# A two-layer decoder on one core: attentions set closer together, a recurrence's last product on VectorE, and a table load moved

## The chip, the cores and the metric

The kernel runs on one core of one Trainium2 chip. The time is the device time of one execution in microseconds. Five engines run their own instruction streams and meet only at semaphores: TensorE (PE; its weight loads are PEld), VectorE (DVE), ScalarE (ACT), GpSimd (POOL) and SyncE (SP, which issues the DMAs). TensorE writes to PSUM, of which the kernel uses six banks of 128 x 512 as a ring and two (ACC) for the values of the cross attentions.

## The reference

```python
x = x + attn0(layernorm(x))            # 16 heads of 8
x = x + cross0(layernorm(x), ctx)      # 8 heads of 64, 512 context tokens
x = x + mixer(layernorm(x))            # 16 heads of 8; tokens in two classes by a similarity
x = x + delta(layernorm(x))            # recurrence over 256 tokens, gated output
x = x + cross1(layernorm(x), ctx)      # 16 heads of 64, 512 context tokens
x = x + ffn(layernorm(x))              # ternary weights, gelu, layernorm
```

Here x is 2 batches of 256 tokens of 128 features in float32, ctx is 2 x 512 x 96. The cross attentions are softmax(q k^T / 8) v for each head, projected back to 128 features. The recurrence is, for each head with an 8 x 8 state,

```python
state = state * (1.0 - bb * kk) + bb * (vt[..., :, None] * kt[..., None, :])
out_t = jnp.einsum('bhij,bhj->bhi', state, qt)
```

The kernel must return the sum of all in float32.

## The kernel before

All work is cut into jobs, named (kind, phase, batch b, unit u, i). `schedule()` writes one list of them, the plan, and each engine walks this same list and issues its own part of every job (lines 712, 1030, 1260, 561). So the order of the plan is the order on each engine; a job that waits on an engine holds all later jobs of that engine. There is no planner of costs: the order is written by hand.

**Order within attentions.** `attentions()` (line 83) lays the units of several attentions on a line of steps. Unit k has its base step s = 2k + late, where `late` is the fourth number of its part; the third, `start`, says from which step on its preparations may come. A unit of a cross attention (two heads) has: Q and Q2, the queries in two half-precision parts, at s - 8 or later; M0 and M1 (`maxima`, line 621), scores of which VectorE takes the row maxima (L1274), at s - 5 and s - 4 or later; "turn", a transpose of the maxima (L613) that ScalarE copies with a minus sign to `negm` (L1056), at s - 3 or later; S0 and S1 (`scores`, line 644), the transposed scores, 12 matmuls (L662) and then two (L669) that subtract the maxima from `negm`, at s and s + 1, each of which ScalarE exponentiates into `Pc` (L1045); PV0 and PV1, eight matmuls each with the values (L697), at s + 1 and s + 2; den, the sums (GpSimd adds exponentials, L556 to L559; TensorE sums over the tokens, L740; ScalarE takes the logarithm and the exponential of its negative, L1068 and L1069), at s + 3; norm, on VectorE (L1289 to L1291), at s + 4. Within a step the kinds are sorted by `WITHIN` (line 80): turn, S, div, norm, mask, V, K, Q, prep, M, ... PV, dT, den; other jobs follow at the step's end.

**Three such lines.** `one` holds the two batches of attn0 and of cross0, `two` the mixer's, `three` those of cross1. `place_in` puts other jobs (keys, values, layer norms, tails) at given steps. Between `two` and `three` stands a plain list, `ends`, with the first batch's recurrence.

**PSUM.** Jobs take one or two banks of the ring in plan order (line 249). A job that needs two where fewer are left before the end of the ring starts again at bank 0. TensorE waits in `take` (line 605) until the bank's last holder has been read.

**The recurrence.** For each of the jobs sp 0 to 3 of a batch (four heads each): TensorE spreads keys, values and queries (L928); VectorE multiplies (L1444, twice); ScalarE copies the queries (L1167) and adds 1 to the decay (L1170); VectorE scans (L1455, twice, into `d_st`); GpSimd multiplies the states by the queries (L583) and counts `d_prod`. The next scan waits for the last product, since it overwrites `d_st`. In batch 0 job oT (L943) transposes the four products into one sum as they come. The layer norm before it is in three jobs: ln (VectorE statistics; ScalarE root, L1026), ln2 (VectorE scales, L1245), xt (TensorE transposes, ScalarE copies). Job dn2 scales the keys and queries of a batch (VectorE, L1424 to L1429), dt transposes them.

**Fillers.** `WARM` (line 223) says how many matmuls with no result (`keep_busy`, L709) go ahead of a job: 12 before dt of batch 1, 4 before the first ff2.

**The end.** ff1 (Gelu on ScalarE, L1202), fT (transposes, ScalarE copies, L1205), fs (VectorE statistics), fr (ScalarE loads the table set with logarithm and exponential at its start, L1207, then L1209 and L1210), ff2 (the last matmuls, L1006; VectorE, L1511, and the output DMA).

Of the kernel before, what the change touches and what calls it, by code (L numbers as in the profile page):

```python
# [12 lines left out]
ALU = mybir.AluOpType  # L13
# [57 lines left out]
def job(kind, ph="", b=0, u=0, i=0):  # L71
    return kind, ph, b, u, i
# [89 lines left out]
def schedule():  # L162
    a0, x0, f0, y1 = "attn0", "cross0", "mixer", "cross1"

    (K0, K0_), (K1, K1_) = ([[[job("K", n, b, u), job("K2", n, b, u)] for u in range(PHASES[n].U)] for b in range(B)]
                            for n in (x0, y1))
    V0, V1 = [[job("V", x0, 0, i)] for i in range(4)], [[job("V", y1, 0, i)] for i in range(8)]

    def norm(n, b):
        return [[j] for j in norm_jobs(n, b)]  # L170

    one = attentions((a0, 0, -9, 0), (a0, 1, -3, 0), (x0, 0, 14, 2), (x0, 1, 22, 2))
    (ln, ln2, xt), (ln_, ln2_, xt_) = norm(0, 0), norm(0, 1)
    head = ln + ln2 + xt + ln_ + [job("kq", a0, 0)]
    place_in(one, {-8: ln2_, -7: xt_, -4: [job("kq", a0, 1)], -2: [job("vs", a0, 0)], -1: [job("vs", a0, 1)], 0: [job("ctx")]})
    (ln, ln2, xt), (ln_, ln2_, xt_) = norm(1, 0), norm(1, 1)
    mln, mln2, mxt = norm(2, 0)
    zT, out = small_tail(a0, 0)  # L180
    zT_, out_ = small_tail(a0, 1)
    qt, kq, sim, simT, vs = mixer_front(0)[3:]
    place_in(one, {
        2: K0[0], 3: K0_[0], 4: K0[1], 5: K0_[1], 6: K0[2], 7: K0_[2], 8: K0[3], 10: [zT], 11: [out] + ln + V0[0], 12: ln2 + V0[1] + K0_[3], 13: xt + V0[2],
        18: [zT_], 19: [out_] + ln_ + V0[3], 20: ln2_, 21: xt_,
        29: cross_tail(x0, 0) + mln, 30: mln2, 31: mxt, 32: [qt, sim], 33: [kq], 34: [vs], 35: [simT]})

    tern = [job("tern", i=i) for i in range(2)]

    ln, ln2, xt = norm(2, 1)  # L190
    qt, kq, sim, simT, vs = mixer_front(1)[3:]
    classes = V1[0] + cross_tail(x0, 1) + ln + [job("gsum")] + V1[1] + V1[2] + ln2 + xt + [qt, sim, kq, vs, job("tg")] + K1[0] + K1_[0] + [simT, job("cls", f0)] + V1[3] + tern

    two = attentions((f0, 0, -9, 0), (f0, 1, -4, 0))
    qx, rs, rt, rv = registers(0)
    qx_, rs_, rt_, rv_ = registers(1)
    (ln, ln2, xt), (ln_, ln2_, xt_), (ln4, ln24, xt4) = norm(3, 0), norm(3, 1), norm(4, 0)
    zT, out = small_tail(f0, 0)
    zT_, out_ = small_tail(f0, 1)
    dp, dg, dn, dn2, dt, s0, s1, s2, s3, oT, dl, dl2, yT, dout = delta(0)[3:]  # L200
    dp_, dg_, dn_, dn2_ = delta(1)[3:7]
    place_in(two, {
        -8: V1[4], -7: K1[1], -6: K1_[1], -5: K1[2], -4: K1_[2], -3: K1[3], -2: K1_[3], 1: [qx], 3: [rs], 7: [rt], 10: [rv], 11: [zT, qx_], 12: [out, rs_] + ln, 13: ln2 + V1[5], 14: xt,
        15: [dp, rt_], 16: [dn, dn2, dg], 18: [dt]})
    ends = [rv_, s0] + V1[6] + [zT_, s1, out_] + V1[7] + [s2] + ln_ + [s3] + K1[4] + K1_[4] + [oT] + ln2_ + [dl] + xt_ + K1[5][:1] + K1_[5][:1] \
        + [dl2, yT, dp_] + K1[5][1:] + K1_[5][1:] + [dout] + ln4 + K1[6][:1] + K1_[6][:1] + ln24 + xt4 + [dn_] + K1[6][1:] + K1_[6][1:] + [dn2_]
    three = attentions((y1, 0, -9, 0), (y1, 1, 13, 2))
    dt, s0, s1, s2, s3, oT, dl, dl2, yT, dout = delta(1)[7:]
    (ln, ln2, xt), (ln_, ln2_, xt_) = norm(4, 1), norm(5, 0)
    (ln5, ln25, xt5) = norm(5, 1)  # L210
    (h0, h0_), (h1, h1_), (t0, t0_), (t1, t1_) = (hidden(k, b) for k in ("ff1", "fT") for b in range(2))
    place_in(three, {
        -8: [dg_], -6: K1[7], -5: K1_[7] + [dt], -4: [s0], -2: [s1], 0: [s2], 2: [s3], 4: [oT], 5: [dl], 6: [dl2],
        8: [yT], 9: [dout], 10: ln, 11: ln2, 12: xt,
        14: [job("tt")], 16: [job("tt", i=1)], 20: cross_tail(y1, 0) + ln_ + [job("bt")], 21: ln2_, 22: xt_, 23: [job("bc")],
        25: [job("fx")]})
    end = cross_tail(y1, 1) + ln5 + h0 + ln25 + xt5 + h0_ + h1 + t0 + h1_ + [job("fs")] + t0_ + [job("fx", b=1), job("fs", b=1)] \
        + t1 + t1_ + [job("fr")] + [j for b in range(2) for js in hidden("ff2", b) for j in js]
    return head + line(one) + classes + line(two) + ends + line(three) + end
# [5 lines left out]
    job("prep", "mixer", 0, 0): 14,  # L225
    job("turn", "mixer", 0, 0): 4, job("turn", "mixer", 0, 1): 4, job("turn", "mixer", 0, 2): 4,
    job("rt", "mixer", 0): 6, job("dt", "", 0): 16, job("oT"): 6, job("yT", "", 0): 8, job("xt", "", 0, 4): 8,
    job("dt", "", 1): 12, job("sp", "", 1, 1): 5,
    job("xt", "", 1, 5): 8, job("fT", "", 1): 3, job("ff2"): 4,
}  # L230


# [12 lines left out]
def decoder(nc, g, cf, ch, out):  # L245
# [45 lines left out]
    with ExitStack() as ctx:  # L291
# [139 lines left out]
        def after(engine, kind, name="", b=0, u=0, i=0):  # L431

            first, n, _ = banks[kind, name, b, u, i]
            engine.wait_ge(sem(f"bank_free{first}"), n)

        def tiles(b):
            return range(2 * b, 2 * b + 2)

# [79 lines left out]
        def _(pool):  # L518
# [42 lines left out]
            for j in plan:  # L561
# [14 lines left out]
                elif kind == "sp":  # L576
# [3 lines left out]
                    q_ = d_q[u % 2]  # L580
                    if u == 0 and b == 1:
                        after(pool, "oT")
                    alone(v.tensor_tensor(d_terms[u], d_st, q_, ALU.mult), "d_prod")  # L583

                    if b == 1 and u > 0:
# [16 lines left out]
        def _(pe):  # L602
# [109 lines left out]
            for j in plan:  # L712
# [218 lines left out]
                elif kind == "oT":  # L931
# [3 lines left out]
                        dst = take(j)  # L935
                        last = turn_tokens(dst[:, 0, :], lambda t: d_terms[0][:, t * P:(t + 1) * P])
                    for m in range(4 if b == 0 else 0):
                        pe.wait_ge(sem("d_prod"), m + 1)
                        if m == 0:
                            dst = take(j)  # L940
                        for e in range(2):
                            for t in range(2):
                                last = mm(dst[:, 0, t * P:(t + 1) * P], d_terms[m][:, e * S + t * P:e * S + (t + 1) * P], ident,  # L943
                                          start=(m == 0 and e == 0 and t == 0), stop=(m == 3 and e == 1 and t == 1))
# [65 lines left out]
        def _(act):  # L1010
# [19 lines left out]
            for j in plan:  # L1030
# [128 lines left out]
                elif kind == "sp":  # L1159
# [3 lines left out]

                        act.wait_ge(sem("d_tokens"), b + 1)
                    if n >= 3:
                        act.wait_ge(sem("d_prod"), n - 2)
                    A(d_q[u % 2], src[:, 1, :], ACT.Identity)\  # L1167
                        .then_inc(sem("d_qcopy"), 1)
                    act.wait_ge(sem("d_kk"), n)
# [28 lines left out]
                elif kind == "ff1":  # L1198
                    src = arrived(j)
                    if b == 0:  # L1200
                        after(act, "dout", "", 1)
                    A(hb[b][:, i, :], src[:, 0, :], ACT.Gelu).then_inc(freed(j), 1)  # L1202
                elif kind == "fT":
                    src = arrived(j)
                    A(hT[b][:, i, :], src[:, 0, :], ACT.Identity).then_inc(freed(j), 1)  # L1205
                elif kind == "fr":
                    nc.scalar.preload_act_table_set(LN_EXP)  # L1207
                    act.wait_ge(sem("h_var"), 2)
                    then(A(rt1[:, 7, :], rt2[:, 7, :], ACT.Ln))  # L1209
                    A(rstd[:, 7, :], rt1[:, 7, :], ACT.Exp, scale=-0.5).then_inc(sem("h_rstd"), 1)  # L1210
# [2 lines left out]
        def _(dve):  # L1213
# [46 lines left out]
            for j in plan:  # L1260
# [175 lines left out]
                elif kind == "sp":  # L1436
# [12 lines left out]
                    after(dve, *j)  # L1449
                    dve.wait_ge(sem("d_decay"), n)  # L1450
                    if n >= 2:
                        dve.wait_ge(sem("d_prod"), n - 1)
                    for e in range(2):
                        t = slice(e * S, (e + 1) * S)
                        v.tensor_tensor_scan(d_st[:, t], d_kkv[:, e * S:(e + 1) * S], d_kkv[:, 512 + e * S:512 + (e + 1) * S],  # L1455
                                             0.0, ALU.mult, ALU.add).then_inc(sem("d_scan"), 1)
                    dve.wait_ge(sem("d_scan"), 2 * n)
                elif kind == "dl":
                    after(dve, "oT", "", b)
                    variance(6, b, lambda t: d_otok[:, t, :], "d_var")  # L1460
# [89 lines left out]
```

## Time and profile before

| | us |
|---|---|
| median of 3 runs (lowest, highest) | 418.48 (418.44, 419.53) |
| the profiled execution | 419.58 |
| its span | 417.8 |
| TensorE busy in it | 357.5 (86%) |
| VectorE, ScalarE, GpSimd busy | 268.6, 210.2, 120.3 |
| mean granted clock of TensorE | 0.996 |

A line of the timeline reads: start in us from the span's start, duration in us, engine, line of the program, operation, what it writes <- what it reads, shape, count; in brackets the time that the engine stood idle before it and what ended that. Lines of several instructions (x2, x8) give the time over all of them. Matmuls are pipelined, so their durations overlap by some 0.1 to 0.2 us with the next line. "<-issue" is idle time for which the profile names no releaser.

### The profile page before, as it was taken

How to read it: one execution, taken by the hardware profiler on the slowest of the kernel's cores; microseconds unless marked ns; L12 is line 12 of the kernel's file. 1: busy time of each engine (PE TensorE's matmuls, PEld its weight loads, DVE VectorE, ACT ScalarE, POOL GpSimd, SP SyncE). 2: the span in 40 equal slices, each digit the busy share in tenths (PEclk: the TensorE clock that was granted, in tenths of full speed). 3: DMA queues.
4: the chain of work that ended last, by engine and by line, in shares of the span. 5: the costliest groups of instructions: out<-in, count | busy, mean ns of one | idle time of the engine just before them, and what ended most of it. 6: DMA issues, size and time to landing. Idle time of an engine off the chain costs nothing. (4 is left out here: it accounts for less than half of the span.)

```text
span 417.8 us, 7484 instructions
## 1 busy us (share of the span) xinstructions
PE 357.5 (86%) x2813; PEld 205.2 (49%) x2813; DVE 268.6 (64%) x591; ACT 210.2 (50%) x371; POOL 120.3 (29%) x113
## 2 busy tenths in 40 slices
PE   7677689798988989788798997877878999899986
PEld 3443344344554644454465665344444556455555
DVE  6855643666546576776644677969986483867345
ACT  3365467455535454346547543534555663555544
POOL 4000000146454017000000321214866635447500
PEclk9999999999999999999999999999999999999999
DMA  7800000010000000000010000000000000000000
GB/s 194 223 2 1 2 1 2 0 52 2 0 2 2 0 2 1 0 4 1 2 48 6 2 0 2 0 0 2 1 2 2 2 0 2 2 0 3 1 2 25
DMA packets 9688, 6.16 MB, mean 15 GB/s; under 512 B 3755, under 2 KB 8758, under 8 KB 9654
## 3 DMA queue, kind: packets, MB, share of 16 engines
q1 hardware_dynamic: 9654, 5.69, 5.3%
q8 instruction: 23, 0.38, 0.4%
q14 instruction: 11, 0.09, 0.1%
HBM read 5.39 MB, written 0.26 MB: 14 GB/s over the span
## 5 line engine op out<-in xcount | busy, mean ns | idle before, releaser
L1274 DVE TENSOR_REDUCE mxw<-PS 128x2 f32<-128x1024 f32 x48 | 58.5, 1221 | 23.3 <-PE PS L641 23.0
L1045 ACT ACTIVATE Pc<-PS 128x1024 f32<-128x1024 f32 x48 | 49.1, 1022 | 22.5 <-PE PS L669 21.3
L556 POOL TENSOR_TENSOR Psum<-Pc 128x512 f32<-128x512 f32 x24 | 31.0, 1291 | 96.6 <-ACT Pc L1045 95.8
L1271 DVE TENSOR_REDUCE mx<-PS 128x4 f32<-128x1024 f32 x32 | 39.0, 1224 | 21.2 <-PE PS L634 21.2
L697 PE MATMUL ACC<-Pc,V 128*64 128x256 f32 x384 | 52.0, 392 | 0.0
L558 POOL TENSOR_TENSOR Psum<-Psum,Pc 128x512 f32<-128x512 f32 x22 | 27.9, 1267 | 38.6 <-ACT Pc L1045 38.2
L1045 ACT ACTIVATE Ps<-PS 128x1024 f32<-128x1024 f32 x32 | 32.7, 1021 | 11.4 <-PE PS L653 10.6
L697 PEld LDWEIGHTS ACC<-Pc,V 128*64 128x64 f32 x384 | 23.4, 136 | 23.6 <-issue 15.2
L709 PE MATMUL PS<-ones_h 128*128 128x512 f16 x114 | 29.4, 404 | 1.9 <-POOL ones_h L527 1.0
L559 POOL TENSOR_TENSOR Psum<-Psum,Pc 128x512 f32<-128x512 f32 x22 | 28.0, 1272 | 1.7
L662 PE MATMUL PS<-Qhl,Khl_a 64*128 64x256 f16 x384 | 26.5, 271 | 1.0 <-DVE scratch L1444 0.5
L653 PE MATMUL PS<-Qm,small_kv 128*128 128x512 f16 x64 | 19.3, 382 | 7.7 <-DVE Khl_a L1324 4.5
L570 POOL TENSOR_TENSOR mid<-mid 128x256 f32<-128x256 f32 x2 | 1.7, 852 | 81.6 <-ACT mid L1150 81.6
L807 PE MATMUL PS<-ctxT,wk_c 96*128 96x512 f32 x48 | 23.6, 596 | 1.4 <-DVE Khl_a L1324 1.4
L1289 DVE TENSOR_TENSOR Zs<-ACC,Zs 128x256 f32<-128x256 f32 x24 | 10.1, 422 | 22.0 <-ACT Zs L1069 21.9
L815 PE MATMUL PS<-wv_c,ctxT 96*128 96x512 f32 x48 | 22.9, 604 | 0.4 <-DVE gam L1480 0.3
L613 PE MATMUL PS<-cst,mxw 128*128 128x128 f32 x48 | 9.9, 288 | 15.5 <-issue 10.9
L634 PE MATMUL PS<-small_kv,Qm 128*128 128x256 f16 x128 | 19.4, 277 | 3.1 <-DVE Khl_a L1324 1.1
L1317 DVE TENSOR_SCALAR Qm<-small_kv,cst 128x256 f16<-128x256 f16 x64 | 14.7, 293 | 10.9 <-PE PS L653 7.8
L662 PEld LDWEIGHTS PS<-Qhl,Khl_a 64*128 64x128 f16 x384 | 16.3, 94 | 9.5 <-issue 6.6
L709 PEld LDWEIGHTS PS<-ones_h 128*128 128x128 f16 x114 | 11.3, 103 | 17.0 <-issue 5.5
L634 PEld LDWEIGHTS PS<-small_kv,Qm 128*128 128x128 f16 x128 | 11.7, 99 | 15.8 <-issue 7.9
(288 smaller groups left out, 683.5 us busy)
## 6 DMA issues: line engine op xcount, KB each, us to landing
Qm<-mrow SPq DMA_DIRECT2D x64, 0.5 KB, 1.7
wq_c<-in_c_Wq_dram SPq DMA_DIRECT2D x1, 512.0 KB, 5.8
spread<-in_c_Wo_dram SPq DMA_DIRECT2D x1, 512.0 KB
Pc<-in_ctx_dram SPq DMA_DIRECT2D x1, 384.0 KB, 4.8
wk_c<-in_c_Wk_dram SPq DMA_DIRECT2D x1, 384.0 KB, 6.7
wv_c<-in_c_Wv_dram SPq DMA_DIRECT2D x1, 384.0 KB, 8.1
csth<-in_const_dram SPq DMA_DIRECT2D x1, 320.0 KB, 5.2
x<-in_x_dram SPq DMA_DIRECT2D x2, 128.0 KB, 2.3
```

The source lines that it names most:

```text
L556: alone(v.tensor_tensor(t, p[:, :, 0, :], p[:, :, 1, :], ALU.add), "sums_done")
L558: alone(v.tensor_tensor(t, t, p[:, :, 0, :], ALU.add), "sums_done")
L559: alone(v.tensor_tensor(t, t, p[:, :, 1, :], ALU.add), "sums_done")
L634: last = mm(dst[:, e, t * S:(t + 1) * S], Qm[:, rank[True, name, b, u] % 4, 2 * i + e, t * P:(t + 1) * P], KQ[:, 0, u, cols(b)], start=Tru ...
L662: mm(dst[:, e, k * S:(k + 1) * S], keys(name, kp, u)[r, kt], q[r, qp, :], start=(n == 0 and k == 0), stop=False)
L697: last = mm(ACC[64 * e:64 * e + 64, c % 2, 0:S], V[:, b * 4 + kt, (2 * u + e) * 64:(2 * u + e + 1) * 64], Pc[:, 2 * (c % 2) + i, (2 * e + ...
L709: mm(dst[:, 0, :], ones_h[:], ones_h[:].unsqueeze(1).to_broadcast([P, 4, P]), start=True, stop=True)
L807: mm(dst[:, 0, :], wk2[name][:, u * P:(u + 1) * P], ctxT[:, b * SC:(b + 1) * SC], start=True, stop=True).then_inc(sem("ring"), 1)
L815: last = mm(dst[:, h, :], ctxT[:, t * P:(t + 1) * P], wv2[name][:, part * 512:(part + 1) * 512], start=True, stop=True)
L1045: e = A(to, src.rearrange("p a c -> p (a c)"), ACT.Exp, scale=PHASES[name].scale)
L1271: last = v.tensor_reduce(to, src.rearrange("p e (t s) -> p e t s", t=2), AX, ALU.max)
L1274: last = v.tensor_reduce(to, src, AX, ALU.max)
```

## The change

In `schedule()`: both batches of cross0 have `late` 1 instead of 2. The second batch of cross1 has `late` 0 instead of 2. In `ends` the last group of the first batch's recurrence (s3) stands ahead of the second batch's ln instead of behind it. The second batch's dn2 leaves the end of `ends` and stands at step -7 of `three`, behind Q, Q2 and dg of that attention. `WARM` has 4 fillers before the second batch's dt instead of 12, and none before ff2.

On the engines: the product of group 3 of batch 0 is made by VectorE right behind its scan, and counted in a semaphore of its own, `d_last`; GpSimd leaves it out; who waited for `d_prod` goes through `made`. ScalarE's load of the table set with logarithm and exponential moves from job fr to right behind the last Gelu.

```diff
-    one = attentions((a0, 0, -9, 0), (a0, 1, -3, 0), (x0, 0, 14, 2), (x0, 1, 22, 2))
+    one = attentions((a0, 0, -9, 0), (a0, 1, -3, 0), (x0, 0, 14, 1), (x0, 1, 22, 1))
...
-    ends = [rv_, s0] + V1[6] + [zT_, s1, out_] + V1[7] + [s2] + ln_ + [s3] + K1[4] + K1_[4] + [oT] + ln2_ + [dl] + xt_ + K1[5][:1] + K1_[5][:1] \
-        + [dl2, yT, dp_] + K1[5][1:] + K1_[5][1:] + [dout] + ln4 + K1[6][:1] + K1_[6][:1] + ln24 + xt4 + [dn_] + K1[6][1:] + K1_[6][1:] + [dn2_]
-    three = attentions((y1, 0, -9, 0), (y1, 1, 13, 2))
+    ends = [rv_, s0] + V1[6] + [zT_, s1, out_] + V1[7] + [s2, s3] + ln_ + K1[4] + K1_[4] + [oT] + ln2_ + [dl] + xt_ + K1[5][:1] + K1_[5][:1] \
+        + [dl2, yT, dp_] + K1[5][1:] + K1_[5][1:] + [dout] + ln4 + K1[6][:1] + K1_[6][:1] + ln24 + xt4 + [dn_] + K1[6][1:] + K1_[6][1:]
+    three = attentions((y1, 0, -9, 0), (y1, 1, 13, 0))
...
-        -8: [dg_], -6: K1[7], -5: K1_[7] + [dt], -4: [s0], -2: [s1], 0: [s2], 2: [s3], 4: [oT], 5: [dl], 6: [dl2],
+        -8: [dg_], -7: [dn2_], -6: K1[7], -5: K1_[7] + [dt], -4: [s0], -2: [s1], 0: [s2], 2: [s3], 4: [oT], 5: [dl], 6: [dl2],
...
-    job("dt", "", 1): 12, job("sp", "", 1, 1): 5,
-    job("xt", "", 1, 5): 8, job("fT", "", 1): 3, job("ff2"): 4,
+    job("dt", "", 1): 4, job("sp", "", 1, 1): 5,
+    job("xt", "", 1, 5): 8, job("fT", "", 1): 3,
...
+        def made(engine, n):
+
+            if n == 4:
+                engine.wait_ge(sem("d_last"), 1)
+            else:
+                engine.wait_ge(sem("d_prod"), n - (n > 4))
...
                         after(pool, "oT")
+                    if b == 0 and u == 3:
+
+                        continue
                     alone(v.tensor_tensor(d_terms[u], d_st, q_, ALU.mult), "d_prod")
...
-                        pe.wait_ge(sem("d_prod"), m + 1)
+                        made(pe, m + 1)
...
-                        act.wait_ge(sem("d_prod"), n - 2)
+                        made(act, n - 2)
...
                     A(hb[b][:, i, :], src[:, 0, :], ACT.Gelu).then_inc(freed(j), 1)
+                    if b == 1 and i == 1:
+                        nc.scalar.preload_act_table_set(LN_EXP)
...
                 elif kind == "fr":
-                    nc.scalar.preload_act_table_set(LN_EXP)
                     act.wait_ge(sem("h_var"), 2)
...
-                        dve.wait_ge(sem("d_prod"), n - 1)
+                        made(dve, n - 1)
...
                     dve.wait_ge(sem("d_scan"), 2 * n)
+                    if b == 0 and u == 3:
+                        v.tensor_tensor(d_terms[3], d_st, d_q[1], ALU.mult).then_inc(sem("d_last"), 1)
```

## Rows read from the trace of the kernel before

**Rows 1.** The page: busy time, share and instructions of each engine.

```profile
PE 357.5 (86%) x2813; PEld 205.2 (49%) x2813; DVE 268.6 (64%) x591; ACT 210.2 (50%) x371; POOL 120.3 (29%) x113
```

**Rows 2.** Waits of TensorE, 85 to 141 us: total, times, longest.

```profile
PE PS L613 <- issue: 5.6, 5, 1.6
...
PE PS L613 <- DVE mxw L1274: 0.4, 1, 0.4
```

**Rows 3.** Timeline, TensorE and VectorE, first cross attention.

```profile
97.34 0.41 PE L613 MATMUL PS<-cst,mxw 128*128 128x128 f32 x2 [0.35 <-issue]
...
104.08 0.41 PE L613 MATMUL PS<-cst,mxw 128*128 128x128 f32 x2 [1.49 <-issue]
...
101.30 0.42 DVE L1289 TENSOR_TENSOR Zs<-ACC,Zs 128x256 f32<-128x256 f32 x1 [1.09 <-ACT Zs L1069]
...
102.77 1.21 DVE L1274 TENSOR_REDUCE mxw<-PS 128x2 f32<-128x1024 f32 x1
```

**Rows 4.** Timeline, second batch of the second cross attention.

```profile
379.20 0.44 PE L613 MATMUL PS<-cst,mxw 128*128 128x128 f32 x2
...
380.05 0.37 ACT L1056 ACTIVATE negm<-PS 128x256 f16<-128x256 f32 x1
...
380.23 0.38 PE L669 MATMUL PS<-negm,one_row 64*128 64x512 f16 x2
...
384.77 0.44 PE L613 MATMUL PS<-cst,mxw 128*128 128x128 f32 x2
```

**Rows 5.** Timeline, TensorE, start of the first cross attention.

```profile
81.80 0.41 PE L613 MATMUL PS<-cst,mxw 128*128 128x128 f32 x2 [1.00 <-DVE mxw L1274]
```

**Rows 6.** Waits of TensorE, 338 to 396 us.

```profile
PE PS L641 <- DVE mxw L1274: 1.5, 1, 1.5
...
PE PS L613 <- issue: 1.1, 2, 0.8
```

**Rows 7.** Timeline, second batch's dt: fillers, and VectorE's wait.

```profile
269.96 2.75 PE L709 MATMUL PS<-ones_h 128*128 128x512 f16 x12 [0.20 <-DVE small_kv L1324]
...
274.81 0.69 DVE L1434 TENSOR_TENSOR scratch<-PS,scratch 128x512 f16<-128x512 f32 x1 [3.19 <-PE PS L641]
```

**Rows 8.** Timeline, first recurrence's end, and a VectorE product of 128 x 512.

```profile
246.99 1.27 POOL L583 TENSOR_TENSOR scratch<-scratch 128x512 f32<-128x512 f32 x1 [3.55 <-DVE scratch L1455]
...
249.66 1.07 ACT L1098 ACTIVATE small_kv<-PS 128x512 f16<-128x512 f32 x2
...
250.00 1.27 DVE L1455 TENSOR_TENSOR_SCAN scratch<-scratch 128x256 f32<-128x256 f32 x2
...
252.72 1.16 PE L943 MATMUL PS<-cst,scratch 128*128 128x128 f32 x8 [2.12 <-POOL scratch L583]
...
253.77 0.44 PE L613 MATMUL PS<-cst,xn 128*128 128x128 f32 x2
...
257.97 0.44 PE L613 MATMUL PS<-cst,wo_c 128*128 128x128 f32 x2 [0.32 <-DVE wo_c L1468]
...
267.46 0.69 DVE L1428 TENSOR_TENSOR scratch<-scratch,kqn 128x512 f32<-128x512 f32 x1
```

**Rows 9.** Timeline, ScalarE, the end.

```profile
407.78 0.60 ACT L1202 ACTIVATE scratch<-PS 128x512 f32<-128x512 f32 x1
...
409.20 1.09 ACT L1205 ACTIVATE scratch<-PS 128x512 f32<-128x512 f32 x2 [0.32 <-PE PS L998]
...
410.31 1.28 ACT L1207 ACT_TABLE_LOAD   x1
...
411.60 0.20 ACT L1209 ACTIVATE rt<-rt 128x4 f32<-128x4 f32 x1
```

**Rows 10.** Windows: length, busy PE, PEld, DVE, ACT, POOL, granted clock, DMA, GB/s.

```profile
16.00:18.00 2.00, 1.03 (x10) 0.80 (x7) 2.00 (x6) 0.50 (x2) 0.00 (x0) 1.00 1.21 317
...
20.00:24.00 4.00, 3.75 (x19) 2.39 (x16) 1.44 (x2) 2.26 (x3) 0.00 (x0) 0.65 0.01 1
...
266.00:276.00 10.00, 7.65 (x40) 4.04 (x39) 6.67 (x13) 4.50 (x10) 2.37 (x3) 1.00 0.00 0
```

## The prediction

> **What bounds the kernel now.** I read the page first: TensorE is busy for 86% of the span, VectorE for 64%, ScalarE and GpSimd for less [rows 1]. So TensorE sets the pace, and time can only come from the places where it stands still or does idle work. Then the waits of TensorE in the stretch of the first cross attention (85 to 141 us), and there one kind of stall stands out: the transpose of the maxima (the "turn", L613) waits 5.6 us "for issue" in five places and 0.4 us for VectorE in a sixth [rows 2]. "Issue" hides the true releaser; the timeline shows it. Two turns stand 6.74 us apart, at 97.34 and 104.08, and the second follows 1.49 us of standstill [rows 3]. On VectorE the reduction that this turn needs starts only at 102.77 and ends at 103.98, 0.10 before the turn, although its matmul had ended about a microsecond earlier; ahead of it in VectorE's order stands the normalisation of an earlier unit, which waits until 101.30 for ScalarE's reciprocal [rows 3]. The order is at fault here, no engine is full. In the second half of the second cross attention the same work goes without this stall: the turns at 379.20 and 384.77 are 5.57 apart [rows 4], and there the normalisation comes before both reductions, not between them.
>
> **Part 1, the first cross attention (late 2 to 1).** Both batches of it move one step closer to the preceding work. A unit's turn now falls into the same step as its first score block, right ahead of it, and VectorE's order becomes normalisation, first reduction, second reduction: the order of rows 4. Behind the second reduction's matmul TensorE has 0.9 us of values and 0.5 of sums to do, as long as the 1.2 us reduction with its handover, so the turn does not wait. Removed: the 5.6 + 0.4 = 6.0 us of [rows 2], and the 1.0 us before the turn of unit 1 [rows 5], 7.0 together.
> Added: the score block ends with two matmuls that read the negated maxima, which ScalarE copies out of the turn. When the turn stands right ahead, that copy is on the path. Its price comes from [rows 4]: turn at 379.20, 12 score matmuls behind it, the two last at 380.23; ScalarE, which had a logarithm and an exponential of the sums ahead of the copy, copies from 380.05 to 380.42. Add some 0.06 to hand over, and the two would start at 380.48: 0.25 us of waiting. Seven units pay it (unit 0 has nothing ahead on ScalarE): 1.75. In two of them the root of a layer norm waits on ScalarE ahead of the exponential that is ahead of the copy, 0.15 more each: 0.3. At the start, where little stands between the first unit's two score blocks, the second needs a bank that the first's exponential (1.02 us) has to leave: 0.75. Removed less added: 7.0 - 2.8 = 4.2 us gained. Bounds: all stalls go and the copies hide, 7.0; or each copy also waits behind a 1.02 us exponential, 7 x 1.27 + 1.05, which is 2.9 lost. I take 4.2, since rows 4 show the exponential over before the logarithm starts.
>
> **Part 2, the second cross attention's second batch (late 2 to 0).** Its order within a step is already that of rows 4, so little is to be won. TensorE waits 1.1 us at two turns and 1.5 at one maxima matmul [rows 6], with scattered waits for banks 2.8. With score blocks standing two steps earlier the first wait is filled, and the 1.5 shrinks to about 0.3, as a block of scores now goes ahead of that matmul. Against it seven copies at 0.25 (the eighth is covered by the bias job's matmuls): 1.75. Gain 2.8 - 0.3 - 1.75 = 0.7. Bounds: 2.8 gained, 7 x 1.27 - 2.8 = 6.1 lost; nearest again the row with the copy, so 0.7.
>
> **Part 3, eight fewer filler matmuls ahead of the second recurrence's transposes, and its key scaling moved behind a query job.** Twelve fillers run from 269.96 for 2.75 us, a pitch of 0.22, and the transposes follow at once; VectorE stands idle for 3.19 us until their result arrives at 274.81 [rows 7]. Eight fewer are 8 x 0.215 = 1.7 us. The moved scaling (dn2, some 1.9 us on VectorE) lets the query's difference go first, so the first maxima matmul no longer waits for it; the fillers still start at about 269.9, since their bank is held by a key job that VectorE finishes at the same time as before, and the scaled keys are ready by about 269.3. Nothing eats the 1.7: the chain of spreads, scans and products to 300 us is one of waits and moves forward whole. Bounds: 0 (the clock falls, below) to 1.75.
>
> **Part 4, the first recurrence's last group.** s3 passes the other batch's norm, and its product goes from GpSimd to VectorE. TensorE stands for 2.12 us at 252.72 for GpSimd's last product [rows 8]. After: VectorE ends the third scan before 246.99, when GpSimd takes it up, and goes straight to the multiplications of s3. The last scan needs GpSimd's third product, 246.99 to 248.26, so it starts at about 248.35 and not at 250.00, and takes 1.27; the product at VectorE's 0.69 [rows 8] ends at 250.4. The transposing matmuls lose their wait. But the norm's statistics, about 1.0 us of four short operations, now come behind that and end at 251.4, and on ScalarE the norm's root stands ahead of the key copies, which ran from 249.66 [rows 8]. They now start at about 251.8, VectorE's key differences end at 253.7, the normalised tokens at 254.8, and TensorE, which took them at 253.77 [rows 8], takes them 1.1 later. Behind them come 1.8 us of keys and eight fillers, then the transposes at 257.97, which had waited 0.32 for VectorE [rows 8]. Of the 1.1 this leaves 0.7 lost. This part moves a wait from the product to the norm and costs 0.7. Bounds: the whole 2.12 gained, 1.1 lost; the ordered copies say loss.
>
> **Part 5, the tail.** The table load (1.28 us at 410.31) stands between the last copy and the logarithm at 411.60 [rows 9]. It moves behind the last Gelu, which ends at 408.38: load to 409.68, then three copies at a pitch of 0.49 (two took 1.09, one 0.60), to 411.25, and the logarithm there: 0.35 gained. The last output matmuls, without four fillers, start 0.7 earlier and stay ahead of VectorE. Bounds: 0 (the copies are late by more) to 1.28.
> The Trainium skill speaks against this move: its page "ScalarE: Activation LUTs" (What ACT_TABLE_LOAD costs) gives a load of about 1.28 us and a drain of about 1.38 besides for every switch. By it the three copies would start at about 411.1 and this part would lose 1.0. The trace has the 1.28 and no drain: the logarithm starts 0.01 after the load [rows 9], so I go by the trace.
>
> **The sum.** 4.2 + 0.7 + 1.7 - 0.7 + 0.35 = 6.25 us. The profiled execution took 419.58 us for a span of 417.8 (1.8 lie around it) and becomes 413.3; it lies 1.1 above the median of the runs, 418.48, which becomes **412.2**.
>
> **The rivals.**
> (a) The freed time is caught by the next limit: roots, exponentials and key or query copies on ScalarE, in its fixed order, end last where VectorE did. For it: part 4, where just that happens. Against it: rows 4 run at 5.57 with the same load. Part 1 gives 2.0, part 2 nothing, the rest as forecast, 1.35: 3.35 gained, 415.1. Chance 0.2.
> (b) The clock of TensorE falls after part 3. It did once: granted 0.65 in 20 to 24 us, so partly at the lower of its levels, 1.2 instead of 2.4 GHz, after TensorE had worked 1.03 of the 2 us from 16 [rows 10]. In 266 to 276 it was busy for 7.65 of 10 us at full clock [rows 10]; without eight fillers it is busy for some 5.9 of 8.3. Price from that row: 4 x 0.35 = 1.4, and as much again if the stretch is longer: 2 lost of the 6.25, 414.2. Chance 0.1.
> (c) Slower: the hand-over from turn to scores. Each of 14 units holds TensorE until ScalarE has copied. Without this cost the change gains 6.25 + 14 x 0.25 = 9.75, so it decides from 0.70 us a unit. Were the copy to find an exponential of 1.02 ahead of it, the wait would be 1.0 or more: 14 - 9.75 = 4.2 lost, 422.7. For it: ScalarE serves strictly in order, and the order has turn and exponentials side by side. Against it: the 0.25 of rows 4. Chance 0.1.
> (d) Better: the copies hide behind the score matmuls and the recurrence keeps some of its 2.12: 3.5 gained on top, 408.7. Chance 0.1.
>
> **How the numbers follow.** Forecast 0.5; the rivals 0.2, 0.1, 0.1, 0.1. A difference of 0.3% (1.3 us) is what a measurement of this kernel can tell. The forecast, (b), (d) and nearly all of (a) lie beyond it on the fast side: 0.87; a mild (c) or a strong (a) ends within it: 0.04; slower 0.09. The range leaves out (c) and the far end of (d): 407.5 to 417.0. The likeliest case alone spans 410 to 414.
>
> **What would show it.** Right: in the first cross attention TensorE's turns are about 5.5 apart (6.4 with a query job), no turn waits, and the two matmuls L669 behind the twelve wait 0.2 to 0.4 for ScalarE's copy; the stretch is 4 to 5 shorter. The second recurrence's transposes come 1.7 earlier relative to the first maxima matmul. In the first recurrence the wait for GpSimd is gone and TensorE's next wait, for the normalised tokens, takes its place, with the following job no earlier. Three copies lie between the table load and the logarithm at the end. Wrong: turns still more than 6 apart without other jobs, L669 waiting 0.7 or more, a granted clock under 1 after 266 us, or a first recurrence that ends earlier by 1 us or more.

## The result, and the profile after

The kernel after takes 418.05 us (median of 20 runs, 415.3 to 420.77), the kernel before in the same rounds 419.61 (20 runs, 418.44 to 421.31): ratio 0.9966, 95% interval [0.9949, 0.9982]. That is 1.6 us faster where 6.25 were forecast. (The forecast of 412.2 started from a median of 418.48 over three runs; over twenty it is 419.61, so of the 5.85 us between 412.2 and 418.05, 1.1 lie in the starting point, and the other 4.7 are gain that didn't come.) The profiled execution of after took 418.87 us with a span of 417.1, 0.7 under that of before. Lines of after stand 10 or 11 higher: L613 is L623, L669 is L679, L1274 is L1285.

Where did the time go? The page alone would mislead: TensorE looks busier than before [rows 1], although it has eight fillers fewer before dt and four fewer before ff2.

```profile
PE 362.0 (87%) x2801; PEld 207.2 (50%) x2801; DVE 270.1 (65%) x592; ACT 209.3 (50%) x371; POOL 118.9 (29%) x112
```

I followed landmarks, instructions of TensorE that both kernels have. The waits in the first cross attention (85 to 137 us) show what became of the 6.0 us of [rows 2]:

```profile
PE PS L623 <- DVE xn L1256: 0.7, 2, 0.4
PE PS L651 <- DVE mxw L1285: 0.2, 1, 0.2
PE ACC L707 <- issue: 0.2, 1, 0.2
```

No turn waits; what is left are short waits for other things. The timeline of the same stretch (start, us, engine, line) has the turns 5.5 apart where [rows 3] had 6.74:

```profile
99.29 0.44 PE L623 MATMUL PS<-cst,mxw 128*128 128x128 f32 x2
99.66 0.83 PE L672 MATMUL PS<-Qhl,Khl_a 64*128 64x256 f16 x12
100.57 0.39 PE L679 MATMUL PS<-negm,one_row 64*128 64x512 f16 x2
...
104.81 0.44 PE L623 MATMUL PS<-cst,mxw 128*128 128x128 f32 x2
```

In before the twelve score matmuls of [rows 4] start here, 0.66 us ahead of the two at 380.23:

```profile
379.57 0.83 PE L662 MATMUL PS<-Qhl,small_kv 64*128 64x256 f16 x12
```

In after it is 0.91 us from the twelve to the two that read the negated maxima: the hand-over costs 0.25. The list of waits doesn't show it; it counts as busy time of TensorE. The first matmul behind this stretch (L870 before, L880 after) comes at 136.99 in place of 140.66, 3.67 earlier. Of these little reaches the end; the next fence has the places. It is the timeline of TensorE from 251 to 275 us:

```profile
251.11 0.44 PE L623 MATMUL PS<-cst,xn 128*128 128x128 f32 x2 [3.17 <-DVE xn L1256]
251.39 2.71 PE L817 MATMUL PS<-ctxT,wk_c 96*128 96x512 f32 x4
253.90 2.79 PE L719 MATMUL PS<-ones_h 128*128 128x512 f16 x8
256.52 0.38 PE L623 MATMUL PS<-cst,wo_c 128*128 128x128 f32 x2
...
268.85 1.39 PE L719 MATMUL PS<-ones_h 128*128 128x512 f16 x4 [1.96 <-DVE small_kv L1335]
270.04 1.91 PE L623 MATMUL PS<-cst,scratch 128*128 128x128 f32 x8
271.75 1.54 PE L833 MATMUL PS<-xnT,wq_c 128*128 128x256 f32 x4
```

GpSimd's wait is gone, and a longer one for the normalised tokens, 3.17 us, stands in its place. The tokens come at 251.11 against 253.77 [rows 8]: the lead is down from 3.67 to 2.66, so part 4 cost 1.0 up to here. Then the same four key matmuls and eight fillers take 2.71 and 2.79 us, in before 1.88 and 1.89. They are the same work, so it is the clock. At 256.52, against 257.97, the lead is 1.45. At the fillers of dt it is 1.11 (268.85 against 269.96 in [rows 7]), and eight transposes that took 1.04 take 1.91. The windows of TensorE (length, busy, granted clock, DMA share, GB/s) say so directly:

```profile
246.00:250.00 4.00, 1.94 (x17) 1.00 0.00 0
250.00:254.00 4.00, 2.89 (x7) 0.79 0.01 2
254.00:258.00 4.00, 4.00 (x23) 0.79 0.00 0
258.00:262.00 4.00, 4.00 (x22) 1.00 0.02 4
...
266.00:270.00 4.00, 2.04 (x8) 0.92 0.00 0
270.00:274.00 4.00, 3.61 (x15) 0.65 0.00 0
...
308.00:312.00 4.00, 3.01 (x26) 0.79 0.00 0
312.00:316.00 4.00, 4.00 (x34) 0.78 0.00 0
```

In before all of these windows stand at 1.00. Three times TensorE had waited (3.17, 1.96 and 2.13 us long), and then part of the time was granted at the lower level, 1.2 instead of 2.4 GHz. The first wait is part 4's. The second comes with the moved scaling: before waits 1.27 and then 0.20 there, and `p3_scaling` below 1.95 at once. The third, of 2.13 us, stands in before too (at 310.61), there with the full clock behind it. Behind it the lead over before is 0.5.

What each slow stretch cost in this execution can be read off the same jobs in a profile that has the full clock there. From the tokens' transposes to the next four key matmuls it is 7.87 us, in `a_fill_xt` (below) 6.18: 1.7. From the fillers of dt to the spreads (L938, in before L928) it is 5.16, in `p3_dt_dn2` 3.96: 1.2. From the turn at 308.99 to the next turn it is 7.86, in before 6.74: 1.1. A fourth stretch, at 0.57 in 20 to 24 us, cost 0.9 by the same reading against `p1_cross0`; the profile of before has that one too [rows 10], at 1.1.

Next the tail, ScalarE's timeline, against [rows 9]:

```profile
408.15 1.28 ACT L1214 ACT_TABLE_LOAD   x1
409.44 1.57 ACT L1217 ACTIVATE scratch<-PS 128x512 f32<-128x512 f32 x3
410.89 0.22 ACT L1220 ACTIVATE rt<-rt 128x4 f32<-128x4 f32 x1
```

The load takes 1.28 us and the next copy starts 0.01 behind it. The Trainium skill's page "ScalarE: Activation LUTs" (What ACT_TABLE_LOAD costs) adds a drain of about 1.38 us; here too the trace has none.

### The profile page after: what moved, and what is told of

Its sections match the earlier page's. It is cut to its first block and busy times, and to the rows that moved or that the text cites. A ratio compares the mean times of both kernels' runs of the same rounds, so it can differ in the third digit from the quotient of the medians.

```text
span 417.1 us, 7448 instructions
## 1 busy us (share of the span) xinstructions
PE 362.0 (87%) x2801; PEld 207.2 (50%) x2801; DVE 270.1 (65%) x592; ACT 209.3 (50%) x371; POOL 118.9 (29%) x112
## 5 line engine op out<-in xcount | busy, mean ns | idle before, releaser
L1285 DVE TENSOR_REDUCE mxw<-PS 128x2 f32<-128x1024 f32 x48 | 58.5, 1221 | 24.0 <-PE PS L651 23.7
L707 PE MATMUL ACC<-Pc,V 128*64 128x256 f32 x384 | 52.9, 397 | 0.2 <-issue 0.2
L719 PE MATMUL PS<-ones_h 128*128 128x512 f16 x102 | 28.2, 424 | 3.6 <-DVE small_kv L1335 2.0
L1036 ACT ACTIVATE rt<-rt 128x2 f32<-128x2 f32 x14 | 2.8, 203 | 34.7 <-DVE rt L1245 34.7
L1078 ACT ACTIVATE Zs<-ACC 128x256 f32<-128x256 f32 x24 | 9.2, 383 | 21.3 <-PE ACC L750 18.3
```

Source lines behind the costliest of these rows:

```text
L707: last = mm(ACC[64 * e:64 * e + 64, c % 2, 0:S], V[:, b * 4 + kt, (2 * u + e) * 64:(2 * u + e + 1) * 64], Pc[:, 2 * (c % 2) + i, (2 * e + ...
L719: mm(dst[:, 0, :], ones_h[:], ones_h[:].unsqueeze(1).to_broadcast([P, 4, P]), start=True, stop=True)
L1285: last = v.tensor_reduce(to, src, AX, ALU.max)
```

## How the runs are read: time against granted clock

The times of one kernel's executions fall in steps, and each execution gives its mean granted clock. The 102 runs of before that went with the experiments: 38 at 1.0 average 418.56 us, 36 at 0.996 419.62, 14 at 0.992 420.83, 6 at 0.988 421.32; the other eight stand at 0.990 and 0.994, between these. The first two steps are 1.1 and 1.2 us, the third 0.5. In the profile of before, at 0.996, the one slow stretch is that of 20 to 24 us, and it cost 1.1. The 20 runs of after: one at 0.996 (415.3), three at 0.991 to 0.992 (416.3), eight at 0.985 to 0.988 (417.8 to 418.1), eight at 0.980 to 0.984 (418.8 to 420.8), none at 1.0. At an equal mean clock after is 4.3 us faster (0.996), 4.5 (0.992) and 3.5 (0.988). Two numbers therefore describe each experiment: its time at equal clock, which is what the order of the work gives, and its median, which has in it how often the clock falls. An equal mean doesn't prove equal places: what a slow stretch costs depends on what stands in it. Part 4 alone, below, is 1.8 us slower than before at an equal 0.988, and with the full clock 0.34 slower.

## The experiments

Theory: the order of the work gives about what was forecast, and where TensorE waits longer, the granted clock takes it back. Rival: the next limit in the schedule catches the gain, whatever the clock.

**Parts alone.** `p1_cross0` is the kernel before with this edit only (both batches; the expectation names one):

```diff
-(x0, 0, 14, 2), (x0, 1, 22, 2)
+(x0, 0, 14, 1), (x0, 1, 22, 1)
```

> The kernel before with part 1 alone: the second batch of the first layer's cross attention turns its products one head later in place of two. Theory (the order gives what it promises, and TensorE's granted clock takes it back in the stretches where TensorE now waits more, 246 to 320 us): this part leaves the fillers of that stretch alone, so most of the 3.7 us that the kernel after has won at simT (140.66 to 136.99) reaches the end: 3.0 to 3.7 us under the kernel before of the same rounds, ratio 0.991 to 0.993, granted clock at least 0.99. Rival (the schedule behind it catches the gain whatever the clock does): simT stands near 137.0, and the end is under 1.5 us sooner, ratio above 0.9965, with a wait behind 140 us longer by the difference at full clock.

Measured 415.51 us against 418.95, ratio 0.992 [0.9896, 0.9945]. Three of six runs are at clock 1.0 and average 414.85, 3.7 under before at 1.0. Forecast were 4.2. The rival falls: nothing later in the schedule catches this gain.

`p2_cross1` has `(y1, 1, 13, 0)` in place of `(y1, 1, 13, 2)`.

> The kernel before with part 2 alone: the second batch of the second layer's cross attention turns its products at once. In the kernel after this stretch lost 0.25 us where 0.7 was forecast as gained. Theory (each turn costs TensorE a hand-over of 0.25 us and the 1.49 us wait for VectorE's sums stays): 0.0 to 0.5 us slower, ratio 1.000 to 1.001. Rival (the loss there was the clock's): 0.5 to 0.7 us faster, ratio 0.9985.

Measured 420.36 against 418.95, ratio 1.0018 [0.9999, 1.0036]; at clock 1.0 418.72 (4 runs), 0.16 slower. The whole list of TensorE's waits from 338 to 396 us:

```profile
PE PS L641 <- DVE mxw L1274: 1.5, 1, 1.5
```

Of [rows 6] the 1.1 at the turns went, the 1.5 did not. The jobs around it show why. In before the score block at 361.96 already stands ahead of the maxima matmul at 364.48, and VectorE starts the reduction that this matmul waits for at 363.12, behind the three operations of a normalisation (L1289 to L1291). Here the order is the same on both engines, 2.9 later: score block 364.82, reduction 366.00, matmul 367.36. By the forecast's own terms that makes 2.8 - 1.5 - 1.75 = 0.45 lost.

`p3_dt_dn2` is part 3; `p3_fillers` and `p3_scaling` are its halves:

```diff
-job("dt", "", 1): 12,
+job("dt", "", 1): 4,
```
```diff
-... + K1_[6][1:]                 -8: [dg_], -7: [dn2_], -6 ...
+... + K1_[6][1:] + [dn2_]        -8: [dg_], -6 ...
```

> The kernel before with part 3 alone: 4 fillers in place of 12 before the dt transposes, and dn2 asked for earlier. Clock theory: TensorE stands still where eight fillers ran, the granted clock falls below 0.95 somewhere in 266 to 320 us in most runs, and the time is between 0.5 us faster and 2 us slower, ratio 0.999 to 1.005, with a wider spread of runs than the kernel before. Rival (it was only the collision of part 4 with part 3): 1.5 us faster as forecast, ratio 0.9965, clock at 0.99 or above.

> The kernel before with 4 fillers in place of 12 before dt.1, scaling not moved. At equal granted clock 1.1 to 1.7 us faster; clock theory: one more stretch at the lower level in most runs (each worth about 1.05 us in the pairs of clock and time of the kernel before: 418.5 at 1.0, 419.6 at 0.996), so the median within 0.5 us of before, ratio 0.998 to 1.001. Rival: 1.7 faster as forecast, ratio 0.996.

> The kernel before with dn2 asked for earlier and 12 fillers. Expected by the forecast: nothing by itself, since the fillers and transposes stand as before, ratio 1.000. Rival: GpSimd's and VectorE's work beside each other costs 0.4 to 0.5 us: ratio 1.001.

Part 3: 419.38 against 418.95, ratio 1.001 [0.9995, 1.0025], with no run at clock 1.0 and six of twelve at 0.992; at equal clock it is 0.9 to 1.6 faster. The fillers alone: 418.88 against 419.58, ratio 0.9995 [0.9974, 1.0016]; 1.8 us faster at 0.996 (417.81, one run), 2.0 at 0.992, 1.0 at 0.988, but again no run at 1.0. Of before 38 of 102 runs stand at 1.0, of these two variants none of 24. TensorE in the second one's trace from 270 us:

```profile
270.00 1.83 PE L709 MATMUL PS<-ones_h 128*128 128x512 f16 x4 [0.21 <-DVE small_kv L1324]
271.61 1.92 PE L613 MATMUL PS<-cst,scratch 128*128 128x128 f32 x8
273.32 1.11 PE L823 MATMUL PS<-xnT,wq_c 128*128 128x256 f32 x4
```

Four fillers last 1.83 us, and the transposes start 0.94 earlier than in before in place of 1.7 and take 0.88 longer. In this execution nothing is left of the 1.7. But these four are the first four of the twelve: they ran slowly before a missing one would have come. In `a_dt12` and `p4_order` (both below) all twelve stand there, and they took 4.30 and 4.43 us in place of 2.75. So it isn't shown that a slow stretch at this place comes from the missing fillers. What goes with their number is the clock some 10 us later. The windows of `p3_dt_dn2`, and then those of `c2_parts1_load`, which has all twelve:

```profile
278.00:282.00 4.00, 2.09 (x22) 0.93 0.00 0
282.00:286.00 4.00, 4.00 (x19) 0.64 0.00 0
```
```profile
278.00:282.00 4.00, 2.83 (x22) 1.00 0.00 0
282.00:286.00 4.00, 2.77 (x27) 1.00 0.02 4
```

Of the seven profiles with four or eight fillers, five have a stretch under full clock in 276 to 288 us (all but after and `c4_load_4`); of the twelve with twelve fillers, none has.

The scaling alone: ratio 1.0005 [0.9988, 1.0022]; at clock 1.0 418.90 (7 runs), 0.34 slower, near the rival's size. VectorE and GpSimd in its trace:

```profile
268.05 0.69 DVE L1428 TENSOR_TENSOR scratch<-scratch,kqn 128x512 f32<-128x512 f32 x1
268.22 1.10 POOL L570 TENSOR_TENSOR mid<-mid 128x256 f32<-128x256 f32 x1 [15.58 <-ACT mid L1150]
268.77 0.83 DVE L1429 SCALAR_TENSOR_TENSOR scratch<-scratch,beta 128x256 f32<-128x256 f32 x1
```

In before this L1429 started at 268.19, 0.05 ahead of GpSimd's product, and took 0.43. Moved 0.6 later it starts in the middle of that product and takes 0.83, until 0.28 behind its end; the keys behind it, and with them TensorE's fillers (270.35 in place of 269.96), come 0.39 later.

`p4_rec` is part 4, `p4_filled` the same with 14 fillers where TensorE then stands:

```diff
+job("xt", "", 1, 3): 14,
```

> The kernel before with part 4 alone: the last group of the first recurrence ahead of the other norm, its product on VectorE. Theory: xt.1.3 comes about 1.0 us later (253.77 to about 254.8) at full clock, TensorE stands about 3.2 us before it, and the granted clock falls in 250 to 258 us; 1.0 to 2.5 us slower, ratio 1.002 to 1.006. Rival (the standstill costs no clock): 0.7 us slower and the clock at 0.99 or above, ratio 1.0015 to 1.002.

> Part 4 alone and 14 fillers in the 3.17 us for which TensorE then stands still before xt.1.3. Clock theory (part 4 alone is 4 us slower because TensorE runs at 0.58 for some 7 us behind the standstill: xt4 came 3.73 later though xt.1.3 came only 1.00 later): granted clock full in 250 to 262 us, xt4 about 1.0 later than before (263.94 to about 265), the time 419 to 420.5, ratio 1.001 to 1.004. Rival (part 4's order alone costs it): 422 to 423.5 as without fillers, ratio 1.007 to 1.010.

Part 4 alone: 423.1 against 418.95, ratio 1.0091 [1.0074, 1.0109], all five runs at 0.987 or 0.988. That is far beyond the 1.0 to 2.5 us that I had expected. With the fillers: 420.09 against 419.52, ratio 1.0014 [0.9992, 1.0035], and at clock 1.0 418.90, 0.34 slower. Adding 14 matmuls that compute nothing takes about 3 us out. The windows of TensorE for part 4 alone:

```profile
250.00:254.00 4.00, 1.60 (x14) 1.00 0.00 0
254.00:258.00 4.00, 3.23 (x6) 0.58 0.02 6
258.00:262.00 4.00, 4.00 (x13) 0.57 0.00 0
262.00:266.00 4.00, 4.00 (x27) 1.00 0.00 0
```

Its timeline in the same stretch:

```profile
254.77 0.69 PE L623 MATMUL PS<-cst,xn 128*128 128x128 f32 x2 [3.17 <-DVE xn L1255]
255.25 3.62 PE L817 MATMUL PS<-ctxT,wk_c 96*128 96x512 f32 x4
258.66 3.27 PE L719 MATMUL PS<-ones_h 128*128 128x512 f16 x8
```

The windows of the filled one:

```profile
254.00:258.00 4.00, 3.85 (x16) 1.00 0.03 6
258.00:262.00 4.00, 4.00 (x29) 1.00 0.00 0
```

And its timeline:

```profile
251.53 3.19 PE L720 MATMUL PS<-ones_h 128*128 128x512 f16 x14
254.87 0.44 PE L624 MATMUL PS<-cst,xn 128*128 128x128 f32 x2 [0.15 <-DVE xn L1256]
255.14 1.88 PE L818 MATMUL PS<-ctxT,wk_c 96*128 96x512 f32 x4
256.86 1.89 PE L720 MATMUL PS<-ones_h 128*128 128x512 f16 x8
```

The tokens come 1.0 and 1.1 later than in before in both, as forecast. Only the standing differs, and with it the 3.62 against 1.88 us of the same four matmuls. To the next key matmuls it is 9.46 us from the tokens' transposes in the one, 6.17 in the other: 3.3 us in one place. This is the clearest pair of the study.

The halves of part 4: the product on VectorE in the old order, and the new order with GpSimd's product.

```diff
-[s2] + ln_ + [s3] +
+[s2, s3] + ln_ +
```

> The kernel before with the last group's product on VectorE, in the order of before. The wait for GpSimd (2.12 us) shrinks by about the 0.6 us by which VectorE's product is shorter, and the keys behind it on VectorE come 0.7 later. Theory: xt.1.3 comes 0.0 to 0.7 us later, ratio 1.000 to 1.003. Rival (the wait for GpSimd was what held the stretch): 0.6 us faster, ratio 0.9985.

> The kernel before with the last group ahead of the other norm, its product left on GpSimd. VectorE is 0.7 us less busy ahead of the norm's statistics than in part 4, so xt.1.3 comes about 0.3 to 0.5 later in place of 1.0; TensorE's standstill is split in two by the transposing matmuls. Clock theory: clock 0.99 or more, ratio 1.000 to 1.003. Rival (it is the order that costs, product or not): ratio 1.006 or more as with both.

Product alone: 420.54 against 419.52, ratio 1.0032 [1.0011, 1.0053]; its only run at clock 1.0 has 418.59, like before. The tokens come 1.05 late (254.82), more than I had expected, but TensorE's wait is in two pieces, 1.46 and 1.14, and the clock is full from 246 to 262 us. Order alone: 422.86, ratio 1.0081 [1.0052, 1.0109], clock 0.984 to 0.992. My expectation for the second was wrong: I had thought that the transposing matmuls between two standstills would hold the clock. The trace has a wait of 0.52, those matmuls, a wait of 2.32, and a granted clock of 0.62 in 254 to 258 us.

`p5_tail` is part 5.

> The kernel before with part 5 alone: the table load behind the last Gelu, no fillers of ff2. Expected by the kernel after's profile: the last norm's Ln 0.45 us sooner and the end by as much, ratio 0.999. Rival: the granted clock in the last 20 us falls (0.96 in 395 to 418 us of the kernel after) and takes it: ratio 1.000 to 1.001.

420.58 against 419.63, ratio 1.0012 [0.9994, 1.0031]. It doesn't separate the two: its two runs at 0.998 have 418.14, about 0.4 better than before at 1.0, the median is worse. The profiled run had 0.67 in 254 to 258 us, where its program is that of before.

**The kernel after with fillers put back**, in both places, at xt.1.3 alone, at dt alone:

```diff
+job("xt", "", 1, 3): 14,          (a_fill_both, a_fill_xt)
-job("dt", "", 1): 4,              (a_fill_both, a_dt12)
+job("dt", "", 1): 12,
```

> The kernel after with TensorE kept busy at both places: 14 fillers before the transposes xt.1.3 (where it stood 3.17 us) and 12 in place of 4 before dt. Clock theory: the granted clock is at least 0.992 in the profiled run and in nearly every run, the slow stretches at 250, 266 and 310 us are gone, and the time is 415 to 416 us, ratio to before 0.990 to 0.993. Rival (the fillers only cost TensorE time, the schedule itself is what ate the gain): 418 to 420 us, ratio 0.997 to 1.001 whatever the clock.

> The kernel after with 14 fillers before the transposes xt.1.3 alone. Clock theory: clock full in 246 to 262 us, the 1.5 us lost there come back; the stretch behind dt still falls in some runs: 416 to 417.5 us, ratio 0.993 to 0.996. Rival: no change from the kernel after, ratio 0.9965 or more.

> The kernel after with 12 fillers again before dt. Clock theory: the dips at 266 to 276 us and 310 us go, that at 250 us stays: 416 to 417.5 us, ratio 0.993 to 0.996. If the fillers are pure cost (forecast's part 3): 0.5 to 1 us slower than the kernel after, ratio 0.998 or more.

All three against 419.63. Both places: 416.45, just above the 415 to 416 expected, ratio 0.9928 [0.9905, 0.9952], clock 0.992 to 1.0, two runs at 1.0 with 415.36. Its profiled run still had 0.57 in 308 to 312 us, where I had expected none. At xt alone: 415.9, 0.9924 [0.9897, 0.9951], better than expected. At dt alone: 419.68, 0.9997 [0.9981, 1.0014], against my expectation: here the eight fillers cost 1.6 us at equal clock (419.49 against 417.87 at 0.988) and the standstill at xt.1.3 keeps its dip, 0.57 in 250 to 254 us. The twelve fillers themselves ran slowly too, 4.30 us in place of 2.75. So it is not that any filler helps. The one that fills the long wait at xt.1.3 costs nothing, since TensorE had nothing else (tokens at 251.00 against 251.11), and pays about 2 us in the median. In its profile the slow stretch of 250 to 258 us is gone, one in 276 to 284 is there. The others stand on the path.

**Combinations.** `c1_parts135` has parts 1, 3 and 5; `c2_parts1_load` part 1 and the moved table load, with all fillers; `c4_load_4` and `c5_load_8` are that with 4 and 8 fillers before dt in place of 12.

> Parts 1, 3 and 5 together, without 2 and 4. If their terms stand as measured one at a time at equal granted clock (3.8, 1.2, 0.4) the time at full clock is 418.5 - 5.4 = 413.1; with the clock at 0.99, as in the run of part 3 alone, 2 us more: 413.5 to 415.5, ratio 0.988 to 0.991. Rival (the clock gives part 3 back wherever it stands): 415 to 416.5, no better than part 1 alone, ratio 0.992 to 0.994.

> Part 1 and the moved table load, with all fillers of before. Terms at equal clock 3.8 and 0.4, and no filler less anywhere, so the clock stays as with part 1 alone (0.988 to 1.0): 414.2 at full clock, median 414.5 to 415.3, ratio 0.990 to 0.992. Rival (the fillers of ff2 were what part 5 gained): no better than part 1 alone, ratio 0.992 to 0.993.

> Part 1, the moved table load, and 4 fillers in place of 12 before dt.1. At full clock 414.3 - 1.7 = 412.6. Clock theory: the granted clock is 0.988 to 0.992 in most runs, which gives the 1.7 back: median 414 to 415.3, ratio 0.989 to 0.992, like the version with 12. Rival (here the clock holds): 412.6 to 413.5, ratio 0.986 to 0.988.

> The same with 8 fillers. At full clock 414.3 - 0.85 = 413.4; the clock theory has fewer runs below 0.996 than with 4: median 413.5 to 414.8, ratio 0.988 to 0.990. Rival (any filler less costs the clock as much as 8): 414.5 to 415.3, ratio 0.990 to 0.992.

| kernel | median us | before | ratio, 95% | at clock 1.0 |
|---|---|---|---|---|
| c1, parts 1, 3, 5 | 415.06 | 419.52 | 0.990 [0.988, 0.992] | no run |
| c2, 12 fillers | 414.40 | 419.58 | 0.9897 [0.9875, 0.9919] | 414.33 (4 runs) |
| c5, 8 fillers | 414.99 | 420.19 | 0.9883 [0.9852, 0.9914] | no run |
| c4, 4 fillers | 413.64 | 420.19 | 0.9855 [0.9825, 0.9885] | 412.64 (1 run) |

c4 beats both kernels: 6 us under before, 4 under after. c2 and c4 differ by the eight fillers alone. At clock 1.0 that is 1.7 us, the forecast of part 3 (c4 has one such run), and at 0.996 1.7 as well (415.47 and 413.75, one run each). In the medians, from different rounds, it is 0.8; by the ratios to before of the same rounds (0.9897, 0.9855) 1.8. So here the clock did not take the eight fillers' gain back: c4 came out where the rival of its expectation had it. c5's ratio fits my account and its median the rival. The intervals of c2, c4 and c5 overlap, so which number of fillers is best stays open. c1 is 1.4 us behind c4; it also moves the scaling (0.34) and drops the fillers of ff2, and it has lower mean clocks (0.988 to 0.992). How the rest divides was not tried. Both c1 and c2 came out within what was expected of them or a little better.

The clock is not set by the program alone. c2 and c4 are the same up to the dt fillers, and both wait 2.1 us for GpSimd, up to 249.04 and 247.91 us. In c2's profiled run the four key matmuls behind it took 1.88, in c4's:

```profile
247.91 1.16 PE L943 MATMUL PS<-cst,scratch 128*128 128x128 f32 x8 [2.11 <-POOL scratch L583]
248.95 0.44 PE L613 MATMUL PS<-cst,xn 128*128 128x128 f32 x2
249.23 3.29 PE L807 MATMUL PS<-ctxT,wk_c 96*128 96x512 f32 x4
```

Of the eleven profiles with this wait of 2.1 us for GpSimd, three have a slow stretch right behind it (c4, `p3_fillers`, `p5_tail`). The wait of 3.17 us had one in every profile in which it wasn't filled (three: after, part 4 alone, `a_dt12`), the one of 2.32 in `p4_order` as well, and none of the three profiles in which it was filled has one there.

## Why the prediction was wrong, by its steps

The step that failed most is that the sum was made at full clock throughout: "nothing eats the 1.7" in part 3, and in part 4 a price of 0.7 for moving a wait. The order of the work gave 5.1 of the 6.25, and slow stretches that before doesn't have took some 3.5 of these.

The steps at full clock, by kernels compared at mean clock 1.0 (part 3's fillers: c4, one run, against c2; part 4: with its wait filled; the table load: c2 against p1):

| step | forecast | measured |
|---|---|---|
| Part 1 | +4.2 | +3.7 |
| Part 2 | +0.7 | -0.16 |
| Part 3, fillers | +1.7 | +1.7 |
| Part 3, scaling | 0 | -0.34 |
| Part 4 | -0.7 | -0.34 |
| Part 5, the load | +0.35 | +0.5 |
| sum | +6.25 | +5.1 |

They add up: the kernel after with both fills should be at 418.56 - 3.7 - 0.5 + 0.16 + 0.34 + 0.34 = 415.2 at clock 1.0, and has 415.36. By the sum after would stand at 413.5 at clock 1.0, an estimate that none of its runs reached. Its median is 4.5 above that, and before's median 419.61 is 1.05 above its 418.56; the difference, 3.5, is what the clock took, if the estimate holds. The profiled execution tests it: 418.87 less its four slow stretches (1.7, 1.2, 1.1, 0.9) is 414.0.

- **Part 1** was right in mechanism and nearly in size, and so was its added hand-over of 0.25 a unit. One term was too dear and one was missing: six copies cost 0.20 to 0.25, 1.4 together, where 2.05 stood with the roots of the norms, and five new short waits, 1.3 together (0.7 of it for normalised tokens), stood in no term.
- **Part 2** failed in "the 1.5 shrinks to about 0.3, as a block of scores now goes ahead of that matmul": the wait stayed at 1.5. A block of scores already stood ahead of it in before, and VectorE's reduction came behind the same normalisation in both. A wait that an order change is to shorten has to be followed to what its releaser itself comes behind.
- **Part 3**, fillers: "nothing eats the 1.7" failed for the part alone, whose median gained nothing, with no run at clock 1.0; in c4 the 1.7 was kept, at equal clock and by the ratios. The scaling was costed at nothing, and I didn't look what would lie beside it on GpSimd once it stood later.
- **Part 4**: "moves a wait from the product to the norm" had the order of events right, and the tokens came 1.0 to 1.1 late. Its real price, though, was in a term that the sum lacked. By moving the next wait, the part makes one standstill of 3.17 us out of one of 2.12 us, and the matmuls behind it run at the lower level: 4.5 us slower in all where 0.7 were forecast (423.1 against 418.56), of which 0.34 are the order and the rest the clock. Against before's median of the same rounds it is 4.15. The 0.7 itself was too high: of the 1.1 by which the tokens are late, more is caught than the wait of 0.32 behind them.
- **Part 5** held for the load (logarithm 0.45 earlier where 0.35 were forecast, by 410.89 and 411.60 less the 0.26 of lead that was there already). That leaving out the fillers of ff2 gains anything was not shown.
- **Rival (b)**, "the clock of TensorE falls after part 3", was right in kind, at a chance of 0.1 and a price of 2, but not in place or price. I had its row, 0.65 in 20 to 24 us [rows 10], and priced one place. There were three, and the dearest lies ahead of part 3, where part 4 had lengthened a wait. For my 1.4 a place the traces give 1.1 to 1.7 in after, and 3.3 in part 4 alone.
- **Rival (a)**, that the schedule catches the gain, fell with p1_cross0 and c4. **Rival (c)**, the hand-over at 0.70 or more, fell with the 0.25.

Not settled: why one execution falls and the next one doesn't at the same place; how the 3.5 us divide over the runs, since the costs by place are those of one execution; and what the granted clock of 0.88 behind 410 us in after's profile costs. Adding fillers at xt.1.3 gave back 2.1 us in the median.

## What to carry to other kernels

Before summing an order change, list TensorE's standstills as they will be after it, with their lengths. Where one grows or fillers go, a slow stretch behind it is a term of the sum and not a rival; fillers inside a wait that stays cost nothing here, those on the path cost their own time. Compare variants at equal granted clock as well as by median: the first says whether the order is better, the second whether it pays.

## What was unexpected of the hardware

- The same four key matmuls took 1.88 us, 2.71, 3.29 or 3.62 depending on the granted clock behind a wait of 2.1 to 3.2 us; the same program had mean clocks from 0.980 to 0.996 in 20 runs.
- A VectorE operation of 128 x 256 (L1429) took 0.43 us where it started just ahead of GpSimd's product and 0.83 where it started inside it; GpSimd's product took 1.10 in place of 0.96. The 0.83 came again in each of the six other profiles with the moved scaling.
- TensorE at 86 to 87% busy says little: after's 362.0 us against 357.5 are fewer matmuls, some at a lower clock, with the hand-overs of 0.25 counted as busy.
